# Moving work at the borders of three stages: loads, per-tile residual, statistics and stores, and the turning of the causal weights

**Profiler page.** The page is one execution under the profiler, slowest core; times in us unless marked ns, Lnnn a source line. Parts: engine busy times, 40 slices in busy tenths (PEclk is TensorE's granted clock), DMA queues, the critical chain, the costliest instruction groups (busy, mean ns, idle before and its releaser), DMA issues.

```text
span 2851.2 us, 70309 instructions
## 1 busy us (share of the span) xinstructions
PE 2523.7 (89%) x27016; PEld 2024.0 (71%) x27016; DVE 1915.1 (67%) x3364; ACT 1707.9 (60%) x4821; POOL 1174.6 (41%) x732
## 2 busy tenths in 40 slices
PE   4898999999779998999989998999968989999995
PEld 3777777777557776777767776777756777777774
DVE  5777777777366665666656665666657777777773
ACT  2777777777545554555545554555547677777773
POOL 5888777777330001000010000000069787777771
PEclk8999999999989999999999999999979999999998
DMA  4111111111100000000000000000001111111111
GB/s 119 31 35 30 29 35 27 35 31 31 29 27 9 7 4 10 9 8 7 1 13 9 7 4 10 9 8 7 1 13 32 31 31 33 30 31 31 33 32 36
DMA packets 81798, 65.28 MB, mean 23 GB/s; under 512 B 38983, under 2 KB 64371, under 8 KB 81523
## 3 DMA queue, kind: packets, MB, share of 16 engines
q1 hardware_dynamic: 81523, 61.57, 8.8%
HBM read 10.17 MB, written 2.10 MB: 4 GB/s over the span
## 4 chain that ended last, share of the span: by engine, by line
PE 69%; DVE 12%; issue 9%; ACT 6%; DMA 1%; SPq 1%; POOL 0%; DVEq 0%; POOLq 0%; ACTq 0%
PE ps_z L901 8%; PE ps_qk L868 7%; PE ps_qk L245 5%; PE ps_z L339 5%; PE ps_v L887 5%; PE ps_s L316 4%; PE ps_t L356 3%; PE ps_z L289 3%; PE ps_w L926 3%; PE ps_v L245 3%; PE ps_w L917 2%; PE ps_t L326 2%; DVE ca_nmax L1222 2%; PE ps_w L931 2%; PE ps_t L887 2%
## 5 line engine op out<-in xcount | busy, mean ns | idle before, releaser
L776 POOL TENSOR_TENSOR rn<-ss,minus_half 128x16 f32<-128x16 f32 x128 | 373.5, 2918 | 157.3 <-DVE ss L665 154.3
L488 ACT ACTIVATE probs<-ps_s,nmax 128x128 f32<-128x128 f32 x1024 | 361.0, 374 | 78.1 <-DVE nmax L676 77.3
L1061 ACT COPY ca_pt<-ps_t 128x128 f32<-128x128 f32 (+3 forms) x384 | 163.2, 425 | 332.1 <-PE ps_t L887 331.9
L770 POOL TENSOR_TENSOR t<-t 128x1024 f32<-128x1024 f32 x128 | 303.6, 2372 | 17.1 <-DVE t L653 16.7
L901 PE MATMUL ps_z<-ca_pt,va 128*64 128x128 f32 x4608 | 307.2, 278 | 0.9 <-DVE ca_z L1200 0.9
L868 PE MATMUL ps_qk<-qm 64*128 64x512 f32 (+2 forms) x1152 | 278.4, 367 | 5.8 <-ACT ca_p L1085 5.8
L1311 POOL TENSOR_SCALAR xn<-x,ca_mv,ca_rstd 128x128 f32<-128x128 f32 x32 | 24.9, 793 | 620.3 <-PE ps_qk L942 620.2
L868 PE MATMUL ps_s<-qm 64*128 64x512 f32 (+2 forms) x1152 | 278.3, 367 | 0.0
L901 PEld LDWEIGHTS ps_z<-ca_pt,va 128*64 128x64 f32 x4608 | 246.4, 137 | 43.9 <-issue 37.5
L608 POOL TENSOR_TENSOR ln_ve<-ln_mv,eps_t 128x4 f32<-128x4 f32 x16 | 3.2, 202 | 637.5 <-DVE ln_mv L601 637.4
L1085 ACT ACTIVATE ca_p<-ps_qk,ca_nmax 128x128 f32<-128x128 f32 (+7 forms) x256 | 189.9, 742 | 117.0 <-DVE ca_nmax L1222 114.4
(11 more groups left out here) (194 smaller groups left out, 6790.2 us busy)
## 6 DMA issues: line engine op xcount, KB each, us to landing
v_mix<-v_cur SPq DMA_DIRECT2D x248, 128.0 KB, 2.3
m_cur<-m_sb SPq DMA_DIRECT2D x32, 256.0 KB, 2.5
h<-y SPq DMA_DIRECT2D x32, 128.0 KB
h<-y SPq DMA_DIRECT2D x32, 127.0 KB
result<-x SPq DMA_DIRECT2D x4, 512.0 KB, 4.2
x<-in_x_in SPq DMA_DIRECT2D x4, 448.0 KB, 7.2
cos_t<-in_rot_cos SPq DMA_DIRECT2D x2, 512.0 KB, 5.6
sin_t<-in_rot_sin SPq DMA_DIRECT2D x2, 512.0 KB, 5.9
```

The source lines that it names most:

```text
L488: e = sc.activation(probs[:, h, :], ps_s[:, P * h:P * h + P], ACT.Exp, bias=nmax[:, v % 2, h:h + 1], accum_out=rsum[:, v % 2, h:h + 1])
L770: g.tensor_tensor(t1[:, s % 2, :, :, :], t1[:, s % 2, :, :, :], t2[:, :, :, :], ALU.add)\
L776: g.tensor_tensor(rn[:, :], ss[:, :], minus_half[:, :], ALU.pow).then_inc(S["powered"], 1)
L1061: sc.copy(ca_pt[:, i % 2, h, GROUP * g:k1, :], ps_t[:, 0:P * (k1 - GROUP * g)])\
```

**Starting point.**

| | us |
|---|---|
| median time of 3 runs | 2854.01 |
| the profiled execution's own time | 2853.17 |
| span of its trace | 2851.2 |
| TensorE (PE) busy | 2523.7 (89%) |
| VectorE (DVE) busy | 1915.1 (67%) |
| ScalarE (ACT) busy | 1707.9 (60%) |
| GpSimd (POOL) busy | 1174.6 (41%) |
| chain that ended last: PE / DVE / issue / ACT / DMA | 69% / 12% / 9% / 6% / 1% |

**Reference program.**

```python
x = x + 0.5 * ffn(layernorm(x))
x = x + causal_attention(layernorm(x)) + b_out   # 16 heads of 64
x = x + 0.5 * ffn(layernorm(x))                  # the same weights as the first
```

```python
for l in range(2):
    q, k, v = split(shift(x) @ wqkv[l])
    q, k = rotate(l2norm(q) * qs[l]), rotate(l2norm(k) * ks[l])
    x = x + local_attention(q, k, v) @ wo[l]
    h = layernorm(shift(x)) * lg[l] + lb[l]
    a, g = split(h @ w1[l] + b1[l])
    x = x + (a * gelu(g)) @ w2[l] + b2[l]
```

**Change tried.** What is computed stays the same. The changes are these:

- Start: the first loads behind tile 0 of `x` are the identity and the first layer's `wqkv`; the rotation tables have a semaphore of their own, as have the masks. The folding of `b1` and the splitting of `w1` and of the second layer's weights move from slots 0 and 2 to slots 3, 4 and 5. The normalisation of tile 0 moves from POOL to DVE (in both passes), and the entry of tile 1 moves behind the first unit.
- In the slots: the residual is added to `x` tile by tile (`finish_tile`); in pass 0 the causal statistics and the normalisation of sequence 0 follow per tile, and in pass 1 the store of each tile.
- Last tile of a pass: `h2` is copied for one sequence at a time.
- Between pass 0 and the causal attention: the weights are loaded, turned and split in slots 66 and 68 of pass 0, into buffers laid out anew.

```diff
+        xn = sb("xn", [P, T, P])
...
-        FIRST = 16 * 7
-        CONSTS = 16 * (14 + 2 + 3 + 2 + HC)
+        FIRST = 16 * 4
+        ROTS = 16 * 3
+        MASKS = 16 * 8
+        CONSTS = 16 * (6 + 2 + 3 + 2 + HC)
...
+                    if p == 0 and s == 4:
+                        pe.wait_ge(S["b1_ready"], 1)
...
+                def turn_heads():
+
+                    pe.wait_ge(wqk_loaded, 16 * 4)
+                    for c_ in range(2):
+                        for j in range(APAIRS):
+                            pe.transpose((ps_qk, ps_s)[c_][:, P * j:P * j + P], wqk_sb[:, c_, j, :], ident[:])\
+                              .then_inc(S[{0: "ca_r_made", 1: "ca_turned", 2: "ca_proj"}.get(APAIRS * c_ + j, "m_made")], 1)
...
-                if p == 0 and s == 0:
+                if p == 0 and s == 3:
                     fold_bias()
...
+                if p == 0 and s == NU + 4:
+                    turn_heads()
...
+                def heads_out():
+                    act.wait_ge(S["m_made"], AH - 3)
+                    for g, done in enumerate(("m_hi", "m_hi", "ca_pt_act", "ca_exp")):
+                        src = (ps_qk, ps_s)[g // 2][:, BANK * (g % 2):BANK * (g % 2) + BANK]
+                        sc.copy(m_sb[:, g // 2, GROUP * (g % 2):GROUP * (g % 2) + GROUP, 0, :],
+                                src.rearrange("p (h k) -> p h k", h=GROUP)).then_inc(S[done], 1)
...
-                if p == 0 and s == 0:
+                if p == 0 and s == 3:
                     split_rest()
...
+        def enter_first(dve, p):
+
+            n = T * p
+            dve.wait_ge(S["ln_rstd"], n + 1)
+            for b in range(B):
+                st = nc.vector.tensor_scalar(y[:, b, 0, :], x[:, b, 0, :], ln_mv[:, b, 0:1], ln_rs[:, b:b + 1],
+                                             ALU.subtract, ALU.mult)
+            st.then_inc(S["ln_out"], 1)
...
             g.tensor_tensor(ln_rs[:, :], ln_ve[:, :], minus_half[:, 0:B], ALU.pow).then_inc(S["ln_rstd"], 1)
+            if t == 0:
+                return
...
+                def finish_tile(m):
+
+                    t = into(m)
+                    dve.wait_ge(S["y2_done"], N + m + 1)
+                    v.scalar_tensor_tensor(x[:, :, t, :], y[:, :, t, :], 0.5, x[:, :, t, :],
+                                           ALU.mult, ALU.add).then_inc(stack_done, 1)
+                    if p == 0:
+                        dve.wait_ge(stack_done, t + 1)
+                        for b in range(B):
+                            st = v.bn_stats(ca_stat[:, b, t, :], x[:, b, t, :])
+                        st.then_inc(S["ca_stats"], 1)
+                        dve.wait_ge(S["ca_stats"], t + 1)
+                        for b in range(B):
+                            st = v.bn_aggr(ca_mv[:, b, t, :], ca_stat[:, b, t, :])
+                        st.then_inc(S["ca_aggr"], 1)
...
+                    if p == 0:
+                        dve.wait_ge(rot_loaded, ROTS)
+                        scale_tables(dve, 0)
...
-                if p == 0 and s == 0:
+                if s == 0:
+                    if p == 0:
+                        dve.wait_ge(x_loaded, 16 * B)
+                    enter_stats(dve, p, 1)
+                if p == 0 and s == 1:
                     make_masks(dve)
+                if p == 0 and s == 3:
                     split_w1(dve)
...
+                if p == 0 and s == NU + 4:
+                    heads_rest()
...
-                if p == 0 and s == 2:
+                if k == 1 and T <= i - 3 < NT - 1:
+                    finish_tile(i - 3)
+                if k == 0 and i - 3 == NT - 1:
+                    finish_tile(i - 3)
+                if p == 0 and s == 4:
                     split_wqkv(dve, 1)
+                if p == 0 and s == 5:
                     scale_tables(dve, 1)
...
+                def enter_causal(t):
+                    pool.wait_ge(S["ca_aggr"], t + 1)
+                    g.tensor_tensor(ca_veps[:, :, t], ca_mv[:, :, t, 1], eps_t[:, 0:B], ALU.add).then_inc(S["ca_veps"], 1)
+                    pool.wait_ge(S["ca_veps"], t + 1)
+                    g.tensor_tensor(ca_rstd[:, :, t], ca_veps[:, :, t], minus_half[:, 0:B], ALU.pow)\
+                     .then_inc(S["ca_rstd"], 1)
+                    pool.wait_ge(S["ca_rstd"], t + 1)
+                    st = g.tensor_scalar(xn[:, t, :], x[:, 0, t, :], ca_mv[:, 0, t, 0:1], ca_rstd[:, 0, t:t + 1],
+                                         ALU.subtract, ALU.mult)
+                    if t == T - 1:
+                        st.then_inc(S["ca_xn"], 1)
...
+                if s == 0:
+                    pool_enter(pool, p, 1)
...
+                if p == 0 and k == 1 and T <= i - 3 < NT - 1:
+                    enter_causal(i - 3 - T)
+                if p == 0 and k == 0 and i - 3 == NT - 1:
+                    enter_causal(T - 1)
...
         def pe_causal(pe):
-            pe.wait_ge(wqk_loaded, 16 * 4)
             pe.wait_ge(S["y2_done"], NT)
-            for c_ in range(2):
-                for j in range(APAIRS):
-                    pe.transpose((ps_qk, ps_s)[c_][:, P * j:P * j + P], wqk_sb[:, c_, j, :], ident[:])\
-                      .then_inc(S[{0: "ca_r_made", 1: "ca_turned", 2: "ca_proj"}.get(APAIRS * c_ + j, "m_made")], 1)
...
-        def add_stack(dve, p, b):
-
-            nc.vector.scalar_tensor_tensor(x[:, b, :, :], y[:, b, 0:T, :], 0.5, x[:, b, :, :],
-                                           ALU.mult, ALU.add).then_inc(stack_done, 1)
-            dve.wait_ge(stack_done, B * p + b + 1)
...
-            def statistics(b):
-                for t in range(T):
-                    st = v.bn_stats(ca_stat[:, b, t, :], x[:, b, t, :])
-                st.then_inc(S["ca_stats"], 1)
-                dve.wait_ge(S["ca_stats"], b + 1)
-                for t in range(T):
-                    st = v.bn_aggr(ca_mv[:, b, t, :], ca_stat[:, b, t, :])
-                st.then_inc(S["ca_aggr"], 1)
-
-            add_stack(dve, 0, 0)
-            statistics(0)
-            for b in range(1, B):
-                add_stack(dve, 0, b)
...
-                pool.wait_ge(S["ca_aggr"], b + 1)
-                g.tensor_tensor(ca_veps[:, b, :], ca_mv[:, b, :, 1], eps_t[:, :], ALU.add).then_inc(S["ca_veps"], 1)
...
                     pool.wait_ge(S["ca_turned"], 1 + b)
-                for t in range(T):
-                    st = g.tensor_scalar(xn[:, t, :], x[:, b, t, :], ca_mv[:, b, t, 0:1],
-                                         ca_rstd[:, b, t:t + 1], ALU.subtract, ALU.mult)
-                st.then_inc(S["ca_xn"], 1)
+                    for t in range(T):
+                        st = g.tensor_scalar(xn[:, t, :], x[:, b, t, :], ca_mv[:, b, t, 0:1],
...
-            rest = [*((probs[W * r:W * r + W, c:c + n, :], src) for r in range(2) for c, n, src in
...
+            masks = [(probs[W * r:W * r + W, c:c + n, :], src) for r in range(2) for c, n, src in
...
+            for dst, src in masks:
+                sp.dma_start(dst, src).then_inc(mask_loaded, 16)
+            rest = [(g_col[:, :], ln_g), (b_col[:, :], ln_b), (b1_col[:, :, :, :], b1),
+                    *((raw_w1(lay), w1[lay, :, :]) for lay in range(DEPTH)),
...
-                    (w2_sb[HROWS[HC - 1]:HROWS[HC - 1] + 1, :, HC - 1, :], b2[0:1, :, :]),
-                    (bout_row[:, :], b_out), *tables[2:],
...
-                    *((raw_w1(lay), w1[lay, :, :]) for lay in range(DEPTH)),
+                    (w2_sb[HROWS[HC - 1]:HROWS[HC - 1] + 1, :, HC - 1, :], b2[0:1, :, :]),
...
+                    *tables[2:], (bout_row[:, :], b_out)]
...
+            def store_tile(t):
+                sp.wait_ge(stack_done, T + t + 1)
+                sp.dma_start(out[:, P * t:P * t + P, :].rearrange("b p d -> p b d"), x[:, :, t, :]).then_inc(stored, 16)
+
+            def load_heads():
+                sp.wait_ge(S["z_made"], NU)
+                for c_, src in enumerate((wq_t, wk_t)):
+                    for r in range(2):
+                        sp.dma_start(wqk_sb[W * r:W * r + W, c_, :, :],
...
-                if k == B - 1 and tile(i - 1):
+                if NU <= s < NU + B:
+                    m, b = NT - 1, s - NU
+                    sp.wait_ge(S["y1_ready"], U + B * m + b + 1)
+                    sp.wait_ge(S["hn_ready"], N + m)
+                    sp.dma_start(h2[:, b, 0:W], y[:, b, into(m), 0:W]).then_inc(S["h2_copied"], 16)
+                    sp.dma_start(h2[1:P, b, W:P], y[0:P - 1, b, into(m), W:P]).then_inc(S["h2_copied"], 16)
+                    sp.dma_start(h2[0:1, b, W:P], y[P - 1:P, b, into(m - 1), W:P]).then_inc(S["h2_copied"], 16)
+                if p == 0 and s == NU + B - 2:
+                    load_heads()
+                if p == 1 and k == 2 and T <= i - 3 < NT - 1:
+                    store_tile(i - 3 - T)
+                if k == B - 1 and tile(i - 1) and i - 1 < NT - 1:
...
+            if p:
+                store_tile(T - 1)
...
```

(111 more changed lines are left out.)

1 line of the change is left out of this document (added).

**After the run.** New time over old: 0.9861, so faster.

| | before | after |
|---|---|---|
| median time, us | 2853.34 (4 runs) | 2812.61 (4 runs) |
| ratio after / before | | 0.9861, 95% interval 0.9849 to 0.9872 |
| the profiled execution's own time, us | 2853.17 | 2809.80 |
| span of its trace, us | 2851.2 | 2808.0 |

The medians differ by 40.7 us and the two traces by 43.2 us, since executions of the kernel after lie up to 9 us apart (2809.80 to 2818.87 us) and its trace is of the shortest one.

What follows compares the result with a forecast made beforehand. TensorE sets the pace overall, but at stage borders the chain of waits runs through transfers, VectorE and GpSimd. Savings of 12 + 17 + 10.5 = 39.5 us less about 4.5 us give net 35 us: 2819 us, between 2804 and 2833.

Steps and rivals of the forecast that it cites:

- the three stretches: Start, border before the causal attention and end: 12, 17 and 10.5 us saved, 39.5 us in sum.
- the work in the slots: Per-tile adds, statistics and stores, in slots where VectorE is also on the chain: cost about 4.5 us over both passes.
- the charge of 7 us for work that returns later: Start: folding and splits return in later slots, partly hidden, with tile 1's entry on GpSimd behind unit 0: 7 us charged.
- the gap before unit 1: Start: unit 1's projection waits behind the folding of b1, which waits for the last constant; removing this saves about 10.8 us.
- an earlier unit 0: Start: unit 0, at 21.42 us behind rotation tables and tile 1's statistics, was estimated to start 8 us earlier.
- Border to the causal attention: First residual add to transposes of xn: 16.5 us become about 4, 12.5 saved; with the copy of h2, 17 us.
- the copy of h2: Last tile, ahead of the border and at the end: 8.67 us for four sequences, 4 for one; 4.5 us saved each.
- The condition that the weights' loads don't hold it up: Before the causal attention: the 4.5 us saved on the copy of h2 hold only if the weights' loads don't delay it.
- End: End of the kernel: 4.5 us from the copy, about 6 us from one short add and a smaller last store; 10.5 us.
- Restart of the stack: Start of pass 1: a gain of about 0 was expected.
- The way to 2865 us: Slower case: per-tile work and GpSimd's delayed entry hold TensorE 3 us in each of 14 inner tiles; start's saving lost.

**Why the prediction was right, and which term was off.**

**The main cause.** 40.7 us went because three stretches got shorter in which one engine at a time worked and TensorE, busy for 89% of the span, mostly stood: by the two traces the start (16.4 us), the border between pass 0 and the causal attention (18.3 us) and the end (12.8 us). Against them stand 5.2 us that the work moved into the slots cost, and 0.2 us lost in the first-layer tiles. The causal stage came 1.1 us shorter, which no run ties to the change: the same stretch took 1272.6 to 1275.0 us in the traces of five kernels with the change, and 1275.6 us before. That makes the 43.2 us between the traces. 1.4 us of the border's are TensorE's granted clock in one trace (shown below), and the start differs from run to run: two other runs with the same code there began the first copy of h2 1.1 and 2.4 us later than the kernel after (shown at the end). So the start is worth 14 to 16.4 us against the one trace of the kernel before, and the medians, 40.7 us apart, are the better measure of the whole. The prediction had the three stretches at 12, 17 and 10.5 us and the work in the slots at 4.5 us, so 35 us and 2819 us; the time was 2812.61 us.

**Start: the step that failed is the charge of 7 us for work that returns later.** The prediction added 10.8 us for the gap before unit 1, which waited behind the folding of b1, and 8 us for an earlier unit 0, and both held: unit 1 began 18.7 us earlier, unit 0 7.9 us. Of these 18.7 us it charged 7 again, for the folding, the splits and GpSimd's entry of tile 1; by the first copy of h2 only 2.3 us had come back (3.4 and 4.8 us in two other runs with the same code in the start, at a lower granted clock). Two parts were oversized. The folding took 2.55 us of TensorE in its new place, at a granted clock of 1.00, not the 4.72 us that it took at 0.50. And the split of the second layer's weights and its rotation tables are no new cost, since they stood on the chain before as well (from the chain of waits of the kernel before):

```profile
59.47 1.90 DVE wqkv_lo L577 x3
61.37 1.14 DVE cos_t L564
62.51 1.22 DVE sin_t L567 x2
```

These 4.3 us were paid in slot 2 before. Now only the tables, in slot 5, are on the chain (2.3 us); the split of the weights (1.9 us, in slot 4) runs beside TensorE's work. From the chain of waits of the kernel after:

```profile
73.53 1.11 DVE cos_t L590
74.64 1.22 DVE sin_t L593 x2
```

The entry of tile 1 on GpSimd does lie on the chain of the kernel after:

```profile
25.64 1.90 POOL t L857
27.78 1.01 POOL ln_rs L645
28.89 3.15 POOL y L650 x4
32.12 0.88 DVE ln_st L623 x4
```

Its price is read from pass 1, where the same move was made with no folding beside it: from the first projection to the first copy of h2 it took 69.5 us before (2089.49 to 2159.01) and 69.9 us after (2058.39 to 2128.26), so 0.4 us.

**Start: what carries it.** The two gains are not separate, as the sum had them. With the folding and the splits back in slot 0 and all else as after, TensorE stood 17.24 us until the last constant had landed, unit 1 began at 38.90 us and the first copy was issued at 104.39 us, as before the change (104.88); the kernel took 2826.01 us. An earlier unit 0 gains nothing while unit 1 waits for the end of the loads (it began at 38.86 us before the change): the move of the folding and the splits is what frees the start. Of unit 0's own 7.9 us, 1.7 us are the order of the first loads: with the tables ahead of the weights again it began at 15.24 us instead of 13.51. With that order the weights were still there 1.0 us earlier than before the change (10.89 against 11.89 us). The other 5.2 us, by the timelines, are that VectorE no longer scales the tables, waits for the rest of x and takes tile 1's statistics between the weights' arrival and unit 0 (DVE's timeline before, the wait of 2.56 us):

```profile
18.81 0.87 DVE L597 BATCH_NORM_STATS2 ln_st<-x 128x6 f32<-128x128 f32 x4 [2.56 <-DMA x<-in_x_in]
```

**Border to the causal attention: right, in size too.** 12.5 us were expected between the residual and the transposes of xn, as one tile's work takes the place of four whole sequences', and 12.1 us came (16.48 to 4.37). With the causal weights turned behind pass 0 again, these 4.37 us became only 5.35: the early turning doesn't carry it, and the per-tile residual, statistics and normalisation are left. No run put these, or the copy in one piece, back; their share is read from the chains. For the copy of h2 4.5 us were expected; the stretch from the issue of the last copy (of all four sequences before, of the fourth alone after) to the first product of the feed-forward part is 4.9 us shorter (757.36 to 776.23 before, 744.60 to 758.59 after); the half that goes down by one partition runs at 18 GB/s, and for one sequence it has a quarter of the rows. The condition that the weights' loads don't hold it up held: that stretch is 14.0 us here and 13.7 us at the end of pass 1, where no weights are loaded. So the change gave 17.0 us here. Another 1.4 us lie in the slots just ahead and are the clock: the output projection of one unit, at which TensorE began after 1.80 us of idleness in both traces, and what follows it up to the next products took 4.19 us before, at a granted clock of 0.67 (747 to 752 us), and 2.82 us after, at 1.00 (735 to 740 us). The timelines of PE, before and after:

```profile
748.39 1.72 PE L289 MATMUL ps_z<-wo_sb,z_t 128*128 128x128 f32 x8 [1.80 <-ACT z_t L513]
```

```profile
737.00 1.13 PE L295 MATMUL ps_z<-wo_sb,z_t 128*128 128x128 f32 x8 [1.80 <-ACT z_t L530]
```

In pass 1 of the kernel before, at 1.00 (2797 to 2802 us), the same steps took 2.82 us as well.

**End: a little small.** 4.5 us for the copy and 6 us for the residual and the store were expected. From the issue of the last copy to the statistics 4.9 us went (10.17 to 5.26). The copy itself lost more: its transfers ended at about 2782.6 us, and until 2784.21 us the statistics waited for VectorE's work on the tile before, so the copy no longer ends last there. From the last feed-forward add to the end of the span 7.0 us went (10.5 to 3.5): 4.3 us in the adds (5.0 to 0.7) and 2.7 us from the last add to the end (5.5 to 2.8). A further 0.9 us, which the prediction didn't have, came from TensorE's work between them, above all the feed-forward products: L379 at 1.28 and 1.77 us before, at 0.96 and 1.39 us after (L386 there). TensorE's granted clock ahead of them was 0.54 before (2820 to 2828 us), where it was busy for 1.08 us with 4 products, and 0.89 after (2785 to 2792 us), where it was busy for 3.27 us with 26, since products of the tile before now run there. It is no chance of one run: from the last copy's issue to the end it is 29.0 to 29.3 us in all five traces with the shorter copy, and 41.9 us before. No run put the whole-sequence adds and stores or the one copy back at the end, so the shares are read from the chains.

**Work in the slots: right in size, and VectorE is what is left as the cause.** 4.5 us were expected over both passes; it is 4.8 us in pass 0 and 0.4 in pass 1. In pass 0 the second-layer tiles went from 44.14 to 45.07 us. The chain of waits of the kernel after shows what stands in the way in slot 1 of such a tile:

```profile
560.36 0.61 DVE x L762
...
560.99 0.89 DVE ca_stat L767 x4
...
561.99 0.28 DVE ca_mv L771 x3
...
562.28 0.64 DVE q_t L675
```

1.9 us of VectorE's work come ahead of the next unit's `q_t`, on a chain that ran over TensorE there before, and 0.93 us of it were not hidden. With GpSimd's normalisation taken out of the slots the tiles stayed 45.07 us apart, so it isn't GpSimd; and in pass 1, where only the residual add (0.69 us) and the store are in the slot, the tiles stayed at 44.15 us. That leaves the statistics on top of the add, by elimination; no run has a kernel without them in the slots.

**Restart of the stack: right.** Nothing was expected there. The normalisation of tile 0 on VectorE took 2.90 us, against 3.12 us on GpSimd, and the lead went from 30.8 to 31.1 us.

**The way to 2865 us** that was named, 3 us lost in each of 14 inner tiles and a start that gives back all (by the prediction's own terms 27.5 us saved against 42 lost, so nearer 2868), did not come: the second-layer tiles lost 0.93 us each in pass 0 and less than 0.1 us in pass 1.

**What to carry to other kernels.**

At a border between stages look for work that is done for everything after the last piece, and do it piece by piece: what stays behind is one piece's share (16.5 us became 4.4), and the price is the part of it that another engine's slack does not hide (0.93 us per tile here). At a start, find the one wait that ends last: as long as unit 1 waited for the last constant, 8 us of earlier loads and earlier work were worth 0.5 us. Once a wait is cut, look for what ends last now: at the end of pass 1 it is VectorE's work on the tile before, and no longer the copy. Before work that is moved is charged again, check whether it was on the chain in its old place.

**What the runs showed of the hardware.**

The same instructions ran at different lengths in the start of different runs. Up to the copies of the first tiles, the kernels after, with xn normalised at the end, and with the weights turned behind the pass have the same code, and yet issued the first copy of h2 at 88.52, 90.88 and 89.57 us. The windows from 45 to 50 us of these three, in this order (us; busy time of PE, PEld, DVE, ACT, POOL; granted clock of TensorE; DMA share; GB/s):

```profile
45.00:50.00 5.00, 4.73 (x86) 4.03 (x86) 3.79 (x5) 2.63 (x12) 4.92 (x3) 1.00 0.02 5
```

```profile
45.00:50.00 5.00, 4.86 (x46) 4.25 (x47) 3.33 (x4) 1.21 (x4) 4.92 (x3) 0.50 0.01 3
```

```profile
45.00:50.00 5.00, 4.58 (x49) 3.67 (x49) 3.54 (x4) 1.47 (x5) 4.92 (x3) 0.66 0.01 3
```

At 1.00 (2.4 GHz) PE issued 86 products in the 5 us, at 0.50 (1.2 GHz) 46; in the 5 us ahead of them it had been busy for 1.70, 1.09 and 1.39 us at granted clocks of 1.00, 0.90 and 1.00. In the first of these runs the 32 score products of a unit took 1.07 us, in the other two 1.95 us. The clock that TensorE is granted in the start differs from run to run, and the first copy came 1.1 and 2.4 us later in the two runs at the lower one; a difference of that size at the start of a single run tells nothing of a change.

VectorE was hardly faster than GpSimd at the normalisation with two per-partition scalars: four of 128x128 took 2.90 us on VectorE and 3.12 us on GpSimd, where one add of two 128x128 tensors takes VectorE 0.28 us.
